# Row statistics and normalisation of two attentions as per-sequence units of the step order

## The diff under test

The separate statistics blocks go. A block per attention now only issues transfers, one per sequence, the weights behind the first sequence's rows. In the windowed attention two units Y0 and Y1 come ahead of Z in the plan, in the other Y0; they use the existing class `RowStatistics`, which takes the reciprocal root as a power on GpSimd. GpSimd's loop over the sequences is written out. In the filling of the pipeline, the second sequence's Z no longer stands behind the first sequence's T.

```diff
@@ attention_plan
-    others = [("Z", 0, 2)]
+    others = []
+    before_z = [("Y", 0, 2), ("Y", 1, 2)] if windowed else [("Y", 0, 2)]
     for r in range(rounds):
         for s in range(4):
...
+            if before_z:
+                others.append(before_z.pop(0))
+                if not before_z:
+                    last_y = 4 * r + s
+            elif r == 0 and s == last_y + 1:
+                others.append(("Z", 0, 2))
             others.append(("S", 4 * r + s, 0))
@@ attention
-    turned = 3
-    then = shift(rows_to_parts[1:], 1)
+    then = shift(rows_to_parts, 1)
...
-    ahead_of_all = rows_to_parts[:turned] + shift(rows_to_parts[:1], 1) + rows_to_parts[turned:] \
-        + shift([u for u in only(1) if u[0][0] == "V"], -1) + then[:len(then) // 2]
+    ahead_of_all = rows_to_parts + shift([u for u in only(1) if u[0][0] == "V"], -1) + then[:len(then) // 2]
...
-        pending = row_statistics_and(loads)
+        arrived, pending = rows_and(loads)
+        measured = [RowStatistics(pr, name + f"y{n}_", ctx, src) for n in range(2 if windowed else 1)]
@@ attention, gpsimd
-                scale_rows(0)
-                set_ones()
-                scale_rows(1)
-                load_max(0, 0)
-                with pool.Fori(0, NSEQ // 2 - 1) as it:
-                    for c in range(2):
-                        scale_rows(it * 2 + c + 2)
-                        load_max(it, c + 1)
+                def prepare(b):
+                    pool.wait_ge(arrived[b], 16)
+                    pool.sem_inc(rows_in, 1)
+                    for statistics_ in measured:
+                        statistics_.power(pool, b)
+                    scale_rows(b)
+
+                for statistics_ in measured:
+                    statistics_.pool_setup(pool)
+                for b in range(NSEQ):
+                    prepare(b)
+                    if b == 0:
+                        set_ones()
+                    else:
+                        load_max((b - 1) // 2, (b - 1) % 2)
@@ attention, vector, unit Z and the new unit Y
-                        for i in range(TPS):
-                            t = b * TPS + i
-                            ins = dve.tensor_scalar(z[:, i:i + 1, :], src[:, bass.ds(t, 1), :],
-                                                    stats["mean"][:, bass.ds(t, 1)], stats["rstd"][:, bass.ds(t, 1)],
-                                                    ALU.subtract, ALU.mult)
-                        ins.then_inc(z_normed, 1)
+                        measured[-1].refine(dve, b)
+                        measured[-1].normalised(dve, z, b).then_inc(z_normed, 1)
+                    elif kind == "Y" and n == 0:
+                        dve.wait_ge(rows_in, b + 1)
+                        measured[0].sample(dve, b)
+                    elif kind == "Y":
+                        measured[0].refine(dve, b)
+                        measured[0].normalised(dve, src[:, bass.ds(b * TPS, TPS), :], b).then_inc(y_normed, 1)
+                        dve.wait_ge(y_normed, b + 1)
+                        measured[1].sample(dve, b)
@@ build: input_rows in place of input_statistics (sum_rows has the same form, without the fills)
+            with nc.Block() as block:
+                @block.sync
+                def _(sp):
+                    sp.dma_start(consts[:], a["ident"]).then_inc(ident_in, 16)
+                    sp.dma_start(y_res[:, tiles[0]], x_rows[:, tiles[0]]).then_inc(x_in[0], 16)
+                    for dst, source, sem in loads:
+                        sp.dma_start(dst, source).then_inc(sem, 16)
+                    for b in range(1, NSEQ):
+                        sp.dma_start(y_res[:, tiles[b]], x_rows[:, tiles[b]]).then_inc(x_in[b], 16)
+                    sp.wait_ge(zero_ready, 3)
+                    for dst, source, sem in fill:
+                        sp.dma_start(dst, source).then_inc(sem, 16)
...
-                statistics(pr, "sa_", x_res, stats, y_res, stats2, loads=loads + fill, arrivals=x_in)
```

More of the change, by code:

```diff
@@ L210, in attention_plan @@
     units = 4 if windowed else 16
-    weight = {"Z": 0, "S": 4 if windowed else 2, "O": 5, "O1": 5, "H": 2, "T": 2, "J1": 4, "J": 4, "V1": 4, "V": 4}
+    weight = {"Y": 0, "Z": 0, "S": 4 if windowed else 2, "O": 5, "O1": 5, "H": 2, "T": 2, "J1": 4, "J": 4, "V1": 4, "V": 4}
     project = [(k, n, 1) for n in range(2) for k in ("V1", "V")] + [("T", 0, 2), ("T", 1, 2)] \
         + [(k, j, 2) for j in range(NJ) for k in ("J1", "J")]
-    others = [("Z", 0, 2)]
+    others = []
+    before_z = [("Y", 0, 2), ("Y", 1, 2)] if windowed else [("Y", 0, 2)]
     for r in range(rounds):
@@ L245, in attention_plan, with attention @@
     return plan + [("G", 0, 0), ("N", TPS - 1, 1), ("G", 1, 0), ("W", 0, 0), ("W", 1, 0)]
-def attention(pr, name, windowed, src, stats, next_stat, w, cst, psum, qk_parts, row_statistics_and):
+def attention(pr, name, windowed, src, next_stat, w, cst, psum, qk_parts, rows_and):
     nc = pr.nc
@@ L356, in attention @@
         z_normed, z_scaled, z_ready = pr.sem("z_normed"), pr.sem("z_scaled"), pr.sem("z_ready")
+        rows_in, y_normed = pr.sem("rows_in"), pr.sem("y_normed")
         x_done, x_free = pr.sem("bank7_done"), pr.sem("bank7_read")
@@ L438, in set_ones @@
                         pool.wait_ge(setup_done, 2 + odd)
-                if windowed:
-                    pool.wait_ge(weights_in, 16 * NW)
                 def scale_rows(b):
@@ L445, in scale_rows @@
                         return
+                    if b == 0:
+                        pool.wait_ge(weights_in, 16 * NW)
                     pool.wait_ge(z_normed, b + 1)
@@ L1762, in build @@
                  "tmp": pr.sb("tmp", [P, 3, NT])}
-        stats2 = {"stat": pr.sb("stat2", [P, NT, 6]), "mean": pr.sb("mean2", [P, NT]),
-                  "rstd": pr.sb("rstd2", [P, NT]), "tmp": pr.sb("tmp2", [P, 3, NT])}
         qk_parts = nc.dram_tensor("qk_parts", (2, 2, 2, D, SEQ), F32, kind="Internal").ap()
@@ L1770, in build, with input_rows @@
         no_picks = pr.sb("no_picks", [P, TPE, 2], U32)
-        def input_statistics(loads):
-            shares = 4
-            x_in = [pr.sem(f"x_in{h}") for h in range(shares)]
+        def input_rows(loads):
+            x_in = [pr.sem(f"x_in{b}") for b in range(NSEQ)]
             ident_in, zero_ready, zeroed, ident_ready = (pr.sem("ident_in"), pr.sem("zero_ready"), pr.sem("zeroed"),
                                                          pr.sem("ident_ready"))
[L1778 to L1810, removed]
-                statistics(pr, "sa_", x_res, stats, y_res, stats2, loads=loads + fill, arrivals=x_in)
-            return zeroed, 96
@@ L1814, in build @@
-        attention(pr, "a_", True, y_res, stats2, stats["stat"],
+            x_rows = a["x"].rearrange("(t p) d -> p t d", p=P)
+            tiles = [slice(b * TPS, (b + 1) * TPS) for b in range(NSEQ)]
+            fill = [(rows[NTOK:].rearrange("(p j) (c d) -> p (j c) d", p=P, c=4),
+                     zero[:].rearrange("p (o d) -> p o d", o=1).broadcast_to((P, 4 * PAD // P, D // 4)), zeroed)
+                    for rows in (y_sum, a["out"])]
+            fill += [(table.rearrange("(e p j) c -> p e (j c)", e=NE, p=P),
+                      no_picks[:].rearrange("p (o j) c -> p o (j c)", o=1).broadcast_to((P, NE, 2 * TPE)), zeroed)
+                     for layer in picks for table in layer]
@@ new lines, in input_rows, with _ @@
+            with nc.Block() as block:
[10 more added lines that the diff above has]
+                        sp.dma_start(dst, source).then_inc(sem, 16)
+                @block.gpsimd
+                def _(pool):
+                    pool.memset(zero[:], 0.0).then_inc(zero_ready, 1)
+                    pool.memset(no_picks[:], 0).then_inc(zero_ready, 1)
+                    pool.wait_ge(zero_ready, 2)
+                    pool.iota(no_picks[:, :, 0], [[1, TPE]], base=NTOK, channel_multiplier=TPE).then_inc(zero_ready, 1)
+                @block.vector
+                def _(dve):
+                    dve.wait_ge(ident_in, 16)
+                    dve.tensor_copy(ident_bf[:], consts[:]).then_inc(ident_ready, 1)
+                    dve.wait_ge(ident_ready, 1)
@@ L1815, in build @@
+            return x_in, (zeroed, 96)
+        attention(pr, "a_", True, y_res, stats["stat"],
                   {"qk": a["a_qk"], "v": a["a_v"], "o": a["a_o"], "rope": a["rope"], "gain": a["ln1"],
-                   "window": a["window"]}, cst, psum, qk_parts, input_statistics)
+                   "window": a["window"]}, cst, psum, qk_parts, input_rows)
         pr.end_layer()
@@ L1828, in build, with sum_rows, _ @@
             pr.end_layer()
-        def sum_statistics(loads):
-            shares = 4
-            y_in = [pr.sem(f"y_in{h}") for h in range(shares)]
+        def sum_rows(loads):
+            y_in = [pr.sem(f"y_in{b}") for b in range(NSEQ)]
             y_rows = y_sum[0:NTOK].rearrange("(t p) d -> p t d", p=P)
[L1835 to L1840, removed]
```

(12 more changed lines are left out.)

## What the kernel has to compute

```python
def _L0_attn_a_ref(x, wq, wk, wv, wo, w1, w2, w3, ln1_g, ln1_b, ln2_g, ln2_b):
    ...
    h = x + attention(layernorm(x, ln1_g, ln1_b), wq, wk, wv, wo)
    out = h + ffn(layernorm(h, ln2_g, ln2_b), w1, w2, w3)
    return out
...
x = x + _L0_attn_a_ref(_layernorm(x, axis=-1), ...)
x = x + _L0_ffn_ref(_layernorm(x, axis=-1), ...)
x = x + _L0_attn_b_ref(_layernorm(x, axis=-1), ...)
x = x + _L0_ffn_ref(_layernorm(x, axis=-1), ...)
```

## Where the time went without the edit

| what | value |
|---|---|
| median of 3 runs | 2828.58 us (2822.84 to 2831.18) |
| profiled execution, its own time | 2828.36 us |
| its span | 2826.6 us |
| PE busy | 2229.2 us (79%) |
| DVE busy | 1519.3 us (54%) |
| ACT busy | 937.9 us (33%) |
| POOL busy | 666.6 us (24%) |

### One profiled run, no edit

One profiled execution on the slowest core, in us unless ns is written; L12 is line 12 of the kernel. 1 busy time (PEld: TensorE's weight loads), 2 busy tenths in 40 slices (PEclk: granted clock), 3 DMA queues, 4 the chain that ended last, 5 costly groups with the idle time before them and its releaser, 6 DMA issues. The chain is left out here.

```text
span 2826.6 us, 35612 instructions
## 1 busy us (share of the span) xinstructions
PE 2229.2 (79%) x11811; PEld 1427.5 (51%) x11872; DVE 1519.3 (54%) x3206; ACT 937.9 (33%) x1256; POOL 666.6 (24%) x602
## 2 busy tenths in 40 slices
PE   0658888887688882999993578888889823699997
PEld 0224444444476772888883233333333323588886
DVE  7435555554355553555553567777676333455553
ACT  0012222223411110455552024445544611355553
POOL 2111000110133333344442100000000026354443
PEclk9879999999899996999997769999998955799999
DMA  4434442333121111234323623333231051243422
GB/s 135 89 61 76 77 76 57 61 58 54 55 88 41 45 38 50 58 75 105 67 26 90 121 43 62 76 75 67 61 75 24 2 152 31 62 104 68 104 30 26
DMA packets 132634, 188.22 MB, mean 67 GB/s; under 512 B 36846, under 2 KB 82318, under 8 KB 128272
## 3 DMA queue, kind: packets, MB, share of 16 engines
q1 hardware_dynamic: 101776, 156.45, 24.9%
q0 software_dynamic: 30720, 29.99, 7.2%
HBM read 120.50 MB, written 69.60 MB: 67 GB/s over the span
## 5 line engine op out<-in xcount | busy, mean ns | idle before, releaser
L573 DVE TENSOR_REDUCE b_row_max<-banks 128x1 f32<-128x512 f32 x512 | 334.7, 687 | 114.2 <-PE banks L688 100.8
L493 ACT ACTIVATE b_probs<-banks 128x1024 f32<-128x1024 f32 x256 | 254.8, 1026 | 292.8 <-PE banks L724 291.5
L570 DVE TENSOR_REDUCE a_row_max<-banks 128x2 f32<-128x512 f32 (+1 forms) x256 | 147.8, 619 | 201.5 <-PE banks L682 199.7
L493 ACT ACTIVATE a_probs<-banks 128x1024 f32<-128x1024 f32 x128 | 130.5, 1025 | 362.1 <-PE banks L717 362.0
L688 PE MATMUL banks<-b_k_stack,b_q_stack 48*128 48x512 f32 x512 | 222.7, 530 | 27.4 <-DVE b_row_max L573 23.7
L688 PEld LDWEIGHTS banks<-b_k_stack,b_q_stack 48*128 48x128 f32 x512 | 85.9, 197 | 245.3 <-DVE b_row_max L573 219.2
L1304 PE MATMUL banks<-n_rowsT,n_fc_parts 128*128 128x512 f32 x768 | 183.7, 395 | 2.1 <-DVE n_rowsT L1204 2.1
L1304 PE MATMUL banks<-m_rowsT,m_fc_parts 128*128 128x512 f32 x768 | 182.3, 393 | 2.1 <-DVE m_rowsT L1204 2.1
L1224 DVE TENSOR_TENSOR n_hid_parts<-n_hidT,n_hid_parts 128x512 fp32r<-128x512 f32 x128 | 88.7, 693 | 167.0 <-ACT n_hid_parts L1186 167.0
L1319 PE MATMUL banks<-n_hid_parts,n_fc_parts 128*128 128x512 f32 x768 | 178.3, 391 | 0.0
L1319 PE MATMUL banks<-m_hid_parts,m_fc_parts 128*128 128x512 f32 x768 | 178.1, 391 | 0.0
(11 more groups left out here) (234 smaller groups left out, 3845.6 us busy)
## 6 DMA issues: line engine op xcount, KB each, us to landing
qk_parts<-a_parts SPq DMA_DIRECT2D x32, 512.0 KB, 2.8
m_fc<-in_fc SPq DMA_DIRECT2D x16, 1024.0 KB, 7.5
qk_parts<-b_parts SPq DMA_DIRECT2D x32, 512.0 KB, 2.8
n_fc<-in_fc SPq DMA_DIRECT2D x16, 1024.0 KB, 7.3
a_q_stack<-qk_parts SPq DMA_DIRECT2D x96, 128.0 KB, 6.3
a_k_stack<-qk_parts SPq DMA_DIRECT2D x96, 128.0 KB, 9.4
b_q_stack<-qk_parts SPq DMA_DIRECT2D x96, 128.0 KB, 4.4
b_k_stack<-qk_parts SPq DMA_DIRECT2D x96, 128.0 KB, 7.1
```

The costliest lines, as they stand in the source:

```text
L493: act.activation(probs[:, r % 2, s, :], psum[:, 2 + 2 * (n % 2):4 + 2 * (n % 2), :].rearrange("p a c -> p (a c)"), ACT.Exp, scale=SCALE).t ...
L570: ins = dve.tensor_reduce(row_max[:, i, h + odd:h + odd + 3:2], scores, AX.X, ALU.max)
L573: ins = dve.tensor_reduce(row_max[:, i, h:h + 1], psum[:, k % 2, :], AX.X, ALU.max)
```

## Measured

New time over old: 1.0273, so slower.

The changed kernel took 2911.77 us (median of five runs, 2892.05 to 2921.41) against 2831.18 us before (2822.84 to 2838.15): ratio 1.0273, 95% interval 1.0247 to 1.0299. It is slower. A step here is one round of the plan for one sequence, about 79 us before.

A forecast was written before the change was run, and what follows sets the result against it. The attentions' serial starts and, in steady steps, in-order TensorE needing VectorE's maxima set the end. 2828.6 - 12 - 8 + 36 + 16 = 2860, said as 2856 us since stalls may be partly absorbed; range 2818 to 2880.

The forecast's parts named there:

- the price of a step: Six steps per attention preparing a sequence: about 6 us a step windowed (+36), about 2.6 us in the second (+16).
- the windowed step that the prediction worked from: Windowed step with z at 269.3: row work delays the first maximum until about 278, z scaled until about 287.
- the 6 us later that it said: Windowed step: transposes of 281.1 wait for z, scaled until about 287; about 6 us a step.
- some 2: Windowed step: the second score matmul (276.4) waits some 2 us for VectorE's first maximum, due about 278.
- The starts: Serial starts of both attentions get shorter: windowed -12 us, second attention -8 us.
- the forecast 50 us: Windowed start: first transpose at 50 against 56.6, after index fills issued about 31.8 us and about 18 us of work.
- The rival: Steps: stalls vanish in TensorE's existing waits, only shorter starts remain, about 2806 us; faster by over 0.3% given 0.15.

## Review

### Why the prediction was wrong

Forecast were 2856 us and a range of 2818 to 2880; measured were 2911.77. The direction was right, and so was the place of the trouble: VectorE's row work (sampling, power, refining, normalising) at the head of a step, the plan's work on one sequence, holds TensorE. With that work left out of the repeated steps the kernel took 2826.35 us, ratio 0.9984 (0.9947 to 1.0022) to the kernel before, and with the same work moved late into the step before (and one step of each attention fewer behind the loop's branch) it took 2857.57 us: the main cause of the loss is this work at this place.

The step that failed is the price of a step, +36 and +16 us for six steps of each attention. The prediction added TensorE's waits alone, 6 us a step in the windowed attention and 2.6 us in the other, and put at nothing that the matmuls themselves would take longer. Five steps of each attention can be compared; by how many us they are longer than in the kernel before, in two profiles of the changed kernel:

| five steps of | forecast | measured | of it TensorE idle | of it TensorE busy |
|---|---|---|---|---|
| windowed attention | 30 | 40.2 and 48.4 | 20 and 21 | 20 and 27 |
| second attention | 13 | 33.1 and 58.2 | 14 and 12 | 19 and 46 |

So the waits were not priced too low, 43 us against 34 and 33. The 39 and 73 us of longer matmuls are what was left out. In the windowed step that the prediction worked from, the transposes came 20.5 us behind the residual addition (before 15.0), near the 6 us later that it said, though the second score matmul waited 0.72 us and not some 2. That the second attention's 13 us of waiting came out is in part luck, as VectorE's maxima held TensorE for 2.1 us in some steps and for 4.8 to 4.9 us in others, for a reason that the prediction did not have (the second below).

First, the clock. After the wait TensorE's granted clock falls from 1.0 to 0.5, from 2.4 to 1.2 GHz, in the midst of the step. Windows of 10 us from the head of a full-attention step of the changed kernel (stretch, length, TensorE busy, granted clock, DMA share, GB/s):

```profile
1778.60:1788.60 10.00, 7.43 (x31) 0.96 0.00 0
1788.60:1798.60 10.00, 9.90 (x33) 0.55 0.00 0
1798.60:1808.60 10.00, 9.64 (x24) 0.50 0.01 2
1808.60:1818.60 10.00, 9.35 (x26) 0.59 0.14 53
1818.60:1828.60 10.00, 8.52 (x36) 1.00 0.27 105
```

The wait in it was 2.07 us, and some 30 us of matmuls followed at about half the clock; TensorE was busy 82.0 us in this step, and 71.5 us in the same step before. The Trainium skill, on its page "TensorE: Matmul & The Clock Gate", section "HAM oscillation — how this bites in real kernels", says that waits between bursts of matmuls put the engine back to the lower clock, so that the next burst starts slow; these windows agree with it, behind a wait of 2.07 us. With TensorE given useless transposes in its waits, the time fell to 2878.48 us, though VectorE had the same work to do: 33 us below the changed kernel. Not all of the busy time is owed to the new waits: with the row work left out, one profile still had 18 us more of it than the kernel before, at a lower clock and with no more idle time.

Second, late instructions. At the head of a step behind the loop's branch VectorE's sampling began 2.6 to 3.0 us late, waiting for nothing that the profile shows; in the windowed attention 1.7 us more were lost within the sampling. In each of these eight late starts of the two profiles the trace has one packet of the instruction queue q14, which moved 71 in the whole run, and another where each loss of 1.7 us begins; which engine a packet served it does not say. The kernel before has a gap of 2.71 us with such a packet at the same place of the full attention, ahead of the normalising (the trace puts it down to TensorE), but there the maxima behind it came early enough to hold TensorE only 0.71 us. The Trainium skill, page "Runtime: NRT & Kernel Launch", section "Instruction fetch mechanics", says that a taken branch to code that is not held must fetch it before execution goes on; that the gaps sit behind the branch alone agrees with it. With VectorE's loop written out they were gone and the kernel took 2879.70 us; TensorE's idle time in the ten steps was then 16 us above the kernel before, not 33 or 34. Both remedies together gave 2862.13 us, less of a gain than the two single ones added up. That part of what the late instructions cost is the clock, which the longer wait brings down, would explain it and is not shown.

The starts were put at -12 and -8 us. The first transposes did come 7.4 and 7.0 us earlier, near the forecast 50 us in the windowed attention (49.2), and the single loading block did delay the work to 31.4 us as reckoned. But the first residual addition came only 2.5 and 1.8 us earlier. In the windowed attention the second sequence's chain and the stack loads behind its projections used the lead up: its transposes waited 14.2 us for their z, and its scores 9.28 us for the stack. A z early in a pipeline's filling is worth only what its last input lets through.

The rival, that the stalls vanish in waits that TensorE has anyway (2806 us; by its own terms 2828.6 - 20 = 2809), came true in the first step of each attention alone: with its row work left out the first residual addition came no earlier (264.5 us, with it 263.6; in the second attention 214.4 and 214.2 us after the first transfer of its rows). In the other steps TensorE had no waits at the head that were long enough, in the second attention none over 1.2 us before. Moved late into the step before, the row work cost about 29 us instead of 81; what makes up these 29 us stays open.

### What to carry to other kernels

Work that is moved from a serial start into the repeated steps is priced by where it stands in the in-order stream of the engine that others wait for, not by its busy time: here 46 us of VectorE work brought into ten steps (490.4 to 536.3 us busy) cost the kernel 81 us at their heads and 29 at a later place. Price a new wait of the matrix engine twice, once as the wait and once as matmuls behind it at half the clock (here 33 to 34 us of idle time and 39 to 73 us of longer matmuls in ten steps), and look at the granted clock by step before concluding. At the head of a loop's body leave room for instructions that come late, here 2.6 to 3.0 us.

### What was not expected of the hardware

- In the changed kernel a wait of 2.07 us was followed by windows at 0.55, 0.50 and 0.59 of the clock with TensorE busy 9.4 to 9.9 us in each 10: the clock did not come back as soon as matmuls ran without a gap again. A wait of 2.08 us in the same step of a second profile left the step at 0.89, and with the row work left out one step stood at 0.83 though no wait in it was over 1.1 us, so one step cannot be forecast by its wait alone.
- Useless matmuls in TensorE's waits made the changed kernel 33 us quicker (2911.77 to 2878.48 us).
- In the second profile of the changed kernel the two steps of the second attention behind the loop's branch took 96.5 us and the other three 87.8 us, for the same instructions.
- In every late start behind a branch, in both profiles of the changed kernel, the trace shows a packet of the instruction queue; so it does in the kernel before, in a gap that was put down to TensorE.
